# Scores and row maxima five units ahead, and 54 output projection products in the last two head pairs

### What does this kernel compute?

```python
latents = x @ W_down.T
keys = latents @ W_uk.T
values = latents @ W_uv.T
q = (x @ W_q.T)                       # 16 heads of 128
scores = einsum('bhqd,bhkd->bhqk', q, k) / sqrt(128)
attn = softmax(where(causal, scores, -inf))
ctx = einsum('bhqk,bhkd->bhqd', attn, v)
x = x + ctx @ W_o.T
# around it: x = x + 0.5 * moe(layernorm(x)), once before and once after
```

### What was edited?

Scores and row maxima are computed five units ahead of the context products instead of four. Pieces of the queries and ScalarE's and VectorE's work on them move by a few steps. The loops over three pairs on TensorE and ScalarE are written out. The last two pairs hold 54 projection products of token blocks 0 to 2, where the last pair held 18 of block 0. Blocks 0 and 1 lie in the two halves of the query bank (bank 7). Block 4's products of the first seven pairs stand before the wait for the last pair's context.

```diff
-    QUERY_PIECES = {4: (2, 0, 0, 2), 5: (2, 0, 2, 4), 6: (2, 0, 4, 6),
-                    9: (2, 1, 0, 2), 10: (2, 1, 2, 4), 1: (1, 1, 4, 6)}
+    SCORES_LEAD = 5
+    QUERY_PIECES = {3: (2, 0, 0, 2), 4: (2, 0, 2, 4), 5: (2, 0, 4, 6),
+                    8: (2, 1, 0, 2), 9: (2, 1, 2, 4), 10: (2, 1, 4, 6)}
+    FIRST_PIECES = {1: (1, 1, 0, 3), 2: (1, 1, 3, 6), 4: (2, 0, 0, 3), 5: (2, 0, 3, 6),
+                    8: (2, 1, 0, 2), 9: (2, 1, 2, 4), 10: (2, 1, 4, 6)}
-    OUT_BANK = [2, 0, 1, 7, 3, 2, 5, 4]
+    OUT_BANK = [7, 7, 2, 0, 1, 3, 5, 4]
+        def score_bank(i, j):
+            return bank[(i * UNITS + j) % TURN]
+        def out_of(n):
+            return bank[OUT_BANK[n]][:, n % 2 * D:(n % 2 + 1) * D]
...
# SyncE
-                if i + 1 < NP:
+                if 0 < i < NP - 1:
                     move_queries(i + 1, 0)
...
                 sp.dma_start_transpose(far_pT, far_parts).then_inc(far_turned, 16)
+                if i == 0:
+                    move_queries(1, 0)
# GpSimd
             def split_second_queries(i):
                 pool.wait_ge(u_moved[1], i * 64)
                 pool.wait_ge(u_taken, i)
+                pool.wait_ge(u_lo, i * 2 + 1)
# ScalarE
+            def attention_step(i, j):
                 if not beyond(i, j + 3):
-                    exponent(i, r, j + 3)
-                if j == 7 and not beyond(i + 2, 0):
-                    split_queries(i + 2, 0)
-                if j == 2 and not beyond(i + 1, 0):
-                    take_queries(i + 1)
+                    exponent(i, j + 3)
                 if not beyond(i, j + 2) and (j + 2) % UNITS != AFAR:
                     split(i, j + 2)
+                if i == 0 and j == 2:
+                    take_queries(1)
+                if j == 5 and not beyond(i + 2, 0):
+                    split_queries(i + 2, 0)
+                if j == 10 and not beyond(i + 2, 0):
+                    take_queries(i + 2)
...
-            with act.Fori(0, NP // TURN) as turn:
-                for r in range(TURN):
-                    for j in range(1, UNITS + 1):
-                        attention_step(turn * TURN + r, r, j)
-            for i in range(NP // TURN * TURN, NP - 1):
+            for i in range(NP - 1):
                 for j in range(1, UNITS + 1):
-                    attention_step(i, i, j)
+                    attention_step(i, j)
# VectorE
-                if not beyond(i, j + 4):
-                    row_max(i, j + 4)
-                if j == 7 and not beyond(i + 2, 0):
+                if not beyond(i, j + SCORES_LEAD):
+                    row_max(i, j + SCORES_LEAD)
+                if j == 6 and not beyond(i + 2, 0):
                     split_queries(i + 2, 0)
...
             row_max(0, 3)
+            row_max(0, 4)
...
             def add_attention(n):
-                dve.wait_ge(attn_ps, n + 1)
+                dve.wait_ge(attn_ps, max(n, 1) + 1)
# TensorE
-                if not beyond(i, j + 4):
-                    scores(i, r, j + 4)
-                if j in QUERY_PIECES:
+                if not beyond(i, j + SCORES_LEAD):
+                    scores(i, j + SCORES_LEAD)
+                if j in (QUERY_PIECES if i else FIRST_PIECES):
                     piece_of_queries(i, j)
...
-            scores(0, 0, 3)
+            scores(0, 3)
+            scores(0, 4)
             pe.wait_ge(lat_ready, 1)
             pe.wait_ge(m_lo, 4)
-            pe.wait_ge(u_lo, 3)
-            queries(1, 1, 0, 4)
-            attention_step(0, 0, 0)
-            with pe.Fori(0, NP // TURN) as turn:
-...
+            attention_step(0, 0)
+            for i in range(NP - 2):
                 for j in range(1, UNITS + 1):
-                    attention_step(i, i, j)
+                    attention_step(i, j)
...
+            pe.wait_ge(u_taken, NP - 1)
+            for j in range(1, UNITS + 1):
+                if 3 <= j <= 7:
+                    pe.wait_ge(cT_early, 16 * 2 * (j - 2))
+                    project(0, j - 3, j - 2)
+                if 6 <= j <= 9:
+                    project(1, j - 6, j - 5)
+                attention_step(NP - 2, j)
-            ahead = {UNITS - 4: (0, 2), UNITS - 3: (2, 3), UNITS - 2: (3, 4), UNITS - 1: (4, NP - 2)}
+            ahead = {1: (1, 4, 5), 3: (0, 5, 6), 4: (1, 5, 6), 6: (2, 0, 2), 7: (2, 2, 3), 8: (2, 3, 5), 9: (2, 5, 6)}
             for j in range(1, UNITS):
-                if j == min(ahead):
-                    pe.wait_ge(cT_early, 16 * 2 * (NP - 2))
                 if j in ahead:
-                    project(0, *ahead[j])
-                attention_step(NP - 1, NP - 1, j)
-            for n in range(1, HB):
-                project(n, 0, NP - 2)
+                    n, first, until = ahead[j]
+                    pe.wait_ge(cT_early, 16 * 2 * max(until, 5))
+                    project(n, first, until)
+                attention_step(NP - 1, j)
+            project(HB - 1, 0, NP - 2)
             pe.wait_ge(cT_mid, 16 * 2)
+            project(HB, 0, NP - 1)
             pe.wait_ge(cT_last[0], 16 * 2)
             for n in range(HB):
                 project(n, NP - 2, NP)
...
-                if n == HB + 1:
-                    pe.wait_ge(x_added[1], 1)
-                project(n, 0, NP)
+                project(n, NP - 1 if n == HB else 0, NP)
```

More of the change, by code:

```diff
@@ L81, in bass_macaron_moe_mla_moe @@
     LAT_BANK = [2, 1]
-    FIRST_QUERY_BANK = [4, 0]
-    OUT_BANK = [2, 0, 1, 7, 3, 2, 5, 4]
+    FIRST_QUERY_BANK = {(0, 0): 4, (0, 1): 0}
+    OUT_BANK = [7, 7, 2, 0, 1, 3, 5, 4]
     x_d = x_in.rearrange("b s d -> (b s) d").rearrange("(n p) d -> p n d", p=P)
@@ L312, in turned, with query_bank @@
             return sum(k % UNITS != AFAR for k in range(j + 1))
-        def score_bank(r, j):
-            return bank[(r + j) % TURN]
+        def score_bank(i, j):
+            return bank[(i * UNITS + j) % TURN]
+        def out_of(n):
+            return bank[OUT_BANK[n]][:, n % 2 * D:(n % 2 + 1) * D]
+        def query_bank(i, t):
+            return bank[FIRST_QUERY_BANK.get((i, t), QUERY_BANK)]
         def beyond(i, j):
-            return isinstance(i, int) and i * UNITS + j >= NP * UNITS
+            return i * UNITS + j >= NP * UNITS
         @block.sync
@@ L623, in take_queries, with exponent @@
                 act.wait_ge(u_ps, i * 2 + 2)
-                nc.scalar.copy(u_raw[:, :], bank[QUERY_BANK][:, :]).then_inc(u_taken, 1)
+                nc.scalar.copy(u_raw[:, :], query_bank(i, 1)[:, :]).then_inc(u_taken, 1)
             def split_queries(i, t):
-                if not (isinstance(i, int) and i == 0):
+                if i > 0:
                     act.wait_ge(u_moved[t], i * 64)
-                if not (isinstance(i, int) and i < 2):
+                if i > 1:
                     act.wait_ge(u_lo, i * 2)
                 act.wait_ge(u_ps, i * 2 + (t + 1))
-                nc.scalar.copy(stage[:, 0, tokens(t)], bank[FIRST_QUERY_BANK[t] if isinstance(i, int) and i == 0 else QUERY_BANK][:, :]).then_inc(u_hi, 1)
-            def exponent(i, r, j):
+                nc.scalar.copy(stage[:, 0, tokens(t)], query_bank(i, t)[:, :]).then_inc(u_hi, 1)
+            def exponent(i, j):
                 u = j % UNITS
@@ L642, in exponent @@
                     cols = slice(at, at + P * (q + 1))
-                    last = nc.scalar.activation(far_prob[:, cols] if u == AFAR else prob[:, u % 2, cols], score_bank(r, j)[:, cols], ACT.Exp,
+                    last = nc.scalar.activation(far_prob[:, cols] if u == AFAR else prob[:, u % 2, cols], score_bank(i, j)[:, cols], ACT.Exp,
                                                 bias=nmax[:, u, n:n + 1], scale=-1.0)
@@ L649, in split @@
                 nc.scalar.copy(pT_hi[:, j % 2, :], bank[3 + j % 2][:, :]).then_inc(pThi_ready, 1)
-            def attention_step(i, r, j):
+            def attention_step(i, j):
                 if not beyond(i, j + 3):
-                    exponent(i, r, j + 3)
-                if j == 7 and not beyond(i + 2, 0):
-                    split_queries(i + 2, 0)
-                if j == 2 and not beyond(i + 1, 0):
-                    take_queries(i + 1)
+                    exponent(i, j + 3)
                 if not beyond(i, j + 2) and (j + 2) % UNITS != AFAR:
                     split(i, j + 2)
+                if i == 0 and j == 2:
[4 more added lines that the diff above has]
+                    take_queries(i + 2)
             def split_latents(t):
@@ L675, in _ @@
             split_fold(2)
-            exponent(0, 0, 0)
-            exponent(0, 0, 1)
+            exponent(0, 0)
+            exponent(0, 1)
             split_fold(3)
             split(0, 0)
-            exponent(0, 0, 2)
+            exponent(0, 2)
             split_queries(1, 0)
-            attention_step(0, 0, 0)
-            with act.Fori(0, NP // TURN) as turn:
-                for r in range(TURN):
-                    for j in range(1, UNITS + 1):
-                        attention_step(turn * TURN + r, r, j)
```

(62 more changed lines are left out.)

### What did one profiled run look like?

How to read it: one execution, slowest core, us unless ns; L and a number is a source line. 1 busy time by engine, 2 the same in 40 slices (tenths; PEclk the granted TensorE clock), 3 DMA queues, 4 the chain that set the end, 5 groups by cost and what they waited for, 6 DMA issues and landing times.

```text
span 240.8 us, 6921 instructions
## 1 busy us (share of the span) xinstructions
PE 226.4 (94%) x2440; PEld 162.5 (67%) x2460; DVE 196.5 (82%) x591; ACT 155.1 (64%) x309; POOL 116.4 (48%) x179
## 2 busy tenths in 40 slices
PE   8799999999599999999999999999989999999995
PEld 2555469946377676776775867767767888865474
DVE  3988799987669989989899898998999637368793
ACT  2667873855378778787887788878878500344660
POOL 8342776692124676647746676468472400300320
PEclk9999999999889999999999999999999999999999
DMA  6999974011121418338264173432724140000005
GB/s 227 273 384 313 184 140 90 4 44 43 35 55 48 87 32 115 80 80 98 44 131 87 34 121 65 93 88 50 124 46 90 32 58 0 3 0 1 3 1 174
DMA packets 51587, 21.53 MB, mean 89 GB/s; under 512 B 42268, under 2 KB 51304, under 8 KB 51304
## 3 DMA queue, kind: packets, MB, share of 16 engines
q1 hardware_dynamic: 50360, 20.01, 38.1%
q10 hardware_dynamic: 1200, 1.18, 1.4%
HBM read 7.55 MB, written 1.05 MB: 36 GB/s over the span
## 4 chain that ended last, share of the span: by engine, by line
PE 38%; DVE 32%; issue 12%; ACT 10%; POOL 4%; DMA 1%; ACTq 1%; DVEq 0%; POOLq 0%
PE bank L1067 12%; DVE bank L901 11%; PE bank L1360 8%; DVE pT_lo L908 6%; ACT prob L643 4%; PE bank L1175 3%; ACT pT_hi L649 3%; DVE nmax L901 3%; PE bank L1258 2%; DVE craw L916 2%; PE bank L1266 2%; POOL wo_lo L466 2%; PE bank L1285 2%; DMA X<-in_L_attn_x_dram 1%; PE bank L1229 1%
## 5 line engine op out<-in xcount | busy, mean ns | idle before, releaser
L643 ACT ACTIVATE prob<-bank,nmax 128x384 f32<-128x384 f32 (+3 forms) x120 | 57.1, 517 | 24.5 <-DVE nmax L901 24.4
L901 DVE CUSTOM_DVE_ANT_0 bank<-bank,maskneg 128x384 f32<-128x384 f32 (+3 forms) x128 | 60.6, 506 | 1.9 <-PE bank L1258 1.9
L908 DVE TENSOR_TENSOR pT_lo<-bank,pT_hi 128x512 f16<-128x512 f32 x72 | 49.1, 681 | 9.9 <-ACT pT_hi L649 9.9
L649 ACT CAST pT_hi<-bank 128x512 f16<-128x512 f32 x72 | 42.9, 595 | 5.2 <-PE bank L1266 5.0
L1266 PE MATMUL bank<-ident,prob 128*128 128x128 f32 x288 | 45.9, 282 | 0.1
L1285 PEld LDWEIGHTS bank<-lat,pT_hi 128*128 128x128 f16 x288 | 26.8, 96 | 21.9 <-DVE pT_lo L908 16.5
L1285 PE MATMUL bank<-lat,pT_hi 128*128 128x65 bf16 x288 | 34.4, 194 | 3.8 <-DVE pT_lo L908 3.1
L478 POOL TENSOR_TENSOR cst<-craw,rsum 128x256 f32<-128x256 f32 x30 | 18.4, 612 | 38.2 <-DVE rsum L921 38.2
L1258 PE MATMUL bank<-latT_lo,wqo 128*128 128x384 bf16 (+3 forms) x128 | 34.4, 302 | 0.9
L1286 PE MATMUL bank<-lat,pT_hi 128*128 128x64 bf16 x288 | 34.3, 196 | 0.0
L1287 PE MATMUL bank<-lat,pT_lo 128*128 128x65 bf16 x288 | 34.0, 193 | 0.0
(11 more groups left out here) (192 smaller groups left out, 502.3 us busy)
## 6 DMA issues: line engine op xcount, KB each, us to landing
wqo<-stage SPq DMA_DIRECT2D x64, 64.0 KB, 2.0
wqo<-in_L_attn_W_o_dram SPq DMA_DIRECT2D x2, 1024.0 KB, 6.5
wqo<-in_L_attn_W_q_dram SPq DMA_DIRECT2D x1, 2048.0 KB, 13.1
out_dram<-X SPq DMA_DIRECT2D x8, 128.0 KB, 1.8
X<-in_L_attn_x_dram ACTq DMA_DIRECT2D x1, 512.0 KB, 6.4
cT<-in_L_attn_W_uk_dram SPq DMA_DIRECT2D x1, 512.0 KB, 15.1
cT<-in_L_attn_W_uv_dram SPq DMA_DIRECT2D x1, 512.0 KB, 10.2
cT<-in_L_ffn_w_dram SPq DMA_DIRECT2D x1, 384.0 KB, 4.6
```

Of the source, the lines that this page charges most:

```text
L643: last = nc.scalar.activation(far_prob[:, cols] if u == AFAR else prob[:, u % 2, cols], score_bank(r, j)[:, cols], ACT.Exp, bias=nmax[:, u ...
L649: nc.scalar.copy(pT_hi[:, j % 2, :], bank[3 + j % 2][:, :]).then_inc(pThi_ready, 1)
L901: last = nc.vector.tensor_tensor_reduce(out=src[:, at:at + P * (q + 1)], in0=src[:, at:at + P * (q + 1)], in1=maskneg[:, SEQ - P * (q + 1) ...
L908: nc.vector.tensor_tensor(pT_lo[:, j % 2, :], bank[3 + j % 2][:, :], pT_hi[:, j % 2, :], ALU.subtract).then_inc(pTlo_ready, 1)
```

### How fast was the old version?

| | before |
|---|---|
| median of 3 runs | 242.39 us (241.07 to 242.46) |
| profiled execution, time / span | 242.55 us / 240.8 us |
| TensorE busy | 226.4 us (94%) |
| VectorE busy | 196.5 us (82%) |
| ScalarE busy | 155.1 us (64%) |
| GpSimd busy | 116.4 us (48%) |
| chain that ended last | PE 38%, DVE 32%, issue 12%, ACT 10% |
| granted TensorE clock, mean | 0.993 |

### What was predicted before the run?

The prediction took VectorE and TensorE as nearly full, with a wait ring between VectorE and ScalarE setting the attention step. It summed 242.4 - 3.6 - 3.9 + 1.0 = 235.9 us, range 232.3 to 239.6 us.

### What happened to the run time?

Run time went up by 0.81%.

| | before | changed |
|---|---|---|
| median | 242.45 us (20 runs) | 244.18 us (20 runs) |
| ratio, 95% interval | | 1.0081 (1.0059 to 1.0104) |
| span of the profiled execution | 240.8 us | 242.3 us |
| TensorE / VectorE busy | 226.4 / 196.5 us | 223.9 / 199.0 us |

The change makes the kernel 0.8% slower.

What follows compares the result with a forecast made beforehand.

Steps and rivals of the forecast that it cites:

- The step that failed: Attention pairs: maxima ready earlier remove most of VectorE's 1.3 us wait per pair; half taken, 0.6 us, 3.6 us over six.
- The rival: Attention scores: TensorE stalls 0.8 us per pair for exponentials, last pairs lengthen 3.0 us, 246.3 us; chance 0.05 (over 1% slower).
- The reason against it: Score banks in the attention stage: three banks still allow three steps for scores, maximum and exponential; no separate size.
- Tail: Projections alone at the end: 36 products leave at 0.109 us each, saving 3.9 us; last transposing DMAs should stay covered.
- Given back in the last two pairs: Last two pairs: idle room for only part of the 54 projection products placed there, so 1.0 us is added back.
- Written-out loops bring nothing: Loops over pairs: unrolling gains nothing, as the pairs show no bubble at the loop's turn.

### Why was the prediction wrong?

The prediction said 235.9 us (232.3 to 239.6), faster; 244.18 us was measured, slower than before by 0.8%. One step failed and carried the miss.

**The step that failed: an exponential finds its maximum ready, so VectorE's wait for the pT_hi copy goes and a pair is 0.6 us shorter, 3.6 us in all.** The first half came true: ScalarE's wait for maxima fell from 24.4 to 2.5 us over the span. The second did not. VectorE's wait for pT_hi grew from 9.9 to 12.5 us, a steady pair went from 15.90 to 16.98 us, and TensorE's waits in it from 0.33 to 1.64 us. The main cause of the slower time is the lead of five: with four, and all the rest of the change in place, the kernel took 236.74 us (ratio to before 0.9779), 7.4 us less than the changed kernel, with a pair of 15.62 us. Lead five alone in the kernel before took 243.06 us (ratio 1.0006, no difference that shows), with a pair of 16.09 us. So it costs 7.4 us only together with the rest of the change, and even alone it did not give the 0.6 us a pair: ScalarE's wait only moved from the maxima to TensorE's transposes (5.0 to 25.0 us).

What joins them is order within two engines. With three score banks and a lead of five, TensorE must wait for the exponential of unit j + 2 before it writes the scores of unit j + 5, and the context products and transposes stand behind that wait. The change also moved ScalarE's two query copies from ahead of a pT_hi copy to behind it, so right ahead of the exponential that TensorE waits for. Transposes, pT_hi copy, query copy, exponential, scores and context products then follow one another in a closed ring, 3.20 us for two steps. With only the copies put back ahead of the pT_hi copy the changed kernel took 238.82 us, with a pair of 16.07 us and 2.71 us for the same two steps; with only the query and context products put ahead of the waiting scores it took 238.54 us, with 15.99 us. Either opens the ring, and neither makes lead five better than four. So the order of the copies is the larger part of the loss, 5.4 of 7.4 us; how the remaining 2.0 us come about was not parted. With only the query products ahead of the scores it took 242.01 us and kept both long waits. The copies put behind the pT_hi copy in the kernel before with lead five took 245.86 us, 2.8 us more than without that, though only 0.27 us in a steady pair against 0.91 us. The sign was borne out; why the size differs, and why 1.6 us of the loss lie in the first pair and between pairs 6 and 7, is not explained.

The Trainium skill, TensorE: Matmul & The Clock Gate, section "Step-by-step: what each phase is for", says that only weight loads are pulled ahead, while "the MATMULs themselves stay in program order". The changed kernel's trace agrees: the pT_lo block of the next context products was written by 116.55 us (start 115.86, 0.69 long), and they began at 117.41 us, behind scores that had waited until 116.96 us:

```profile
115.86 0.69 DVE L920 TENSOR_TENSOR pT_lo<-bank,pT_hi 128x512 f16<-128x512 f32 x1 [0.82 <-ACT pT_hi L663]
116.96 0.28 PE L1270 MATMUL bank<-latT_hi,wqo 128*128 128x256 bf16 x1 [0.88 <-ACT prob L657]
117.41 0.19 PE L1298 MATMUL bank<-lat,pT_hi 128*128 128x65 bf16 x1
```

**The rival had the mechanism.** The prediction's strongest case against itself, with a chance of 0.05 for a slower kernel, was that scores five ahead wait, ahead of the context products, for the exponential two units ahead. It priced this at 0.8 us a pair, and at 3.0 us what the inserted projections add in the last two pairs, 246.3 us in all. The waits were 1.64 us a pair, the pair 1.08 us longer, and the last two pairs 1.7 us longer (14.50 to 16.17 us for pair 6 to 7, and 7.17 to 7.23 us from there). It had no word of the copies' place, and that its time comes within 2.1 us is in part luck, as it left out 3.27 us at the start. The reason against it, that three banks still allow three steps, counted steps but did not follow the order of TensorE's and ScalarE's queues around them.

**Tail: right.** 36 output projection products leaving the end at 0.109 us each were to give 3.9 us. The projections alone went from 16.37 to 12.45 us, 3.92 us, and run in one piece in the chain of waits, so the transposing DMAs stayed covered.

**Given back in the last two pairs: 1.0 us predicted for the 54 products put there, too small.** With lead four, where TensorE doesn't wait for exponentials at the scores, the stretch from pair 5 to pair 6 is 0.39 us longer than before and the next one 1.81 us. In the first of them TensorE also waits 1.53 us once for the copy u_raw, since the projections of blocks 0 and 1 take over the bank of the queries (1.17 us in the changed kernel). How much of the 2.2 us is this wait and how much the products was not parted.

**Left out of the sum: the start.** The first context copy comes 3.27 us earlier in the changed kernel (3.78 us with lead four). Ahead of the loops, four query products stood behind a wait of 2.95 us for the split of the queries before them, and they no longer do; in the profiled execution TensorE's clock no longer falls there either. The kernel before:

```profile
63.55 0.59 PE L1229 MATMUL bank<-xT_hi,Mq_hi 128*128 128x512 f16 x2 [2.95 <-DVE stage L890]
```

About 1.3 us of the 3.27 us are the clock, by runs of the kernel before at full and at lower clock (241.26 and 242.58 us); the rest, about 2.0 us, goes with the wait.

**Written-out loops bring nothing: not contradicted.** In the kernel before, with the loop, the first context copies of pairs 1 to 5 follow one another at 15.90 us throughout, across the turn of the loop too. Loops written out alone were not run.

So the measured terms are -3.92 us for the tail, -3.27 us at the start, +6.95 us from pair 0 to pair 6 where -3.6 us in all pairs was predicted, +1.67 us from pair 6 to 7 and +0.06 us behind it. They add up to the +1.49 us between the spans.

### What carries over to other kernels?

A deeper software pipeline over the same number of buffers removes a wait at one end and adds one at the other. Before deepening it, write down for each in-order engine what stands behind the new wait, and walk the ring copy by copy; counting free buffers in steps isn't enough. When a change has several parts, try the small one alone and left out: here leaving it out turned a kernel 0.8% slower than before into one 2.2% faster. Where a side copy has to go in somewhere, put it ahead of an operation whose input isn't ready yet, not ahead of the one that another engine waits for.

### What did the runs show of the hardware?

In the profiled executions TensorE's granted clock fell in a stretch of waits ahead of the loops in the kernel before, and not in the changed kernel. The windows of both from 58 to 70 us (busy us of TensorE first, the granted clock third from the end), before and then changed:

```profile
58.00:62.00 4.00, 2.60 (x18) 1.64 (x16) 3.29 (x11) 2.99 (x7) 1.76 (x2) 1.00 0.00 0
62.00:66.00 4.00, 2.45 (x20) 1.69 (x21) 2.07 (x7) 1.52 (x4) 0.00 (x0) 0.84 0.22 52
66.00:70.00 4.00, 3.95 (x32) 2.87 (x32) 2.07 (x7) 2.36 (x5) 0.00 (x0) 0.73 0.43 84
```

```profile
58.00:62.00 4.00, 3.03 (x20) 1.75 (x18) 3.29 (x11) 2.99 (x7) 1.77 (x2) 1.00 0.00 0
62.00:66.00 4.00, 3.66 (x36) 2.70 (x37) 3.88 (x15) 3.35 (x8) 0.00 (x0) 1.00 0.51 105
66.00:70.00 4.00, 3.89 (x55) 2.87 (x54) 3.55 (x12) 3.40 (x8) 1.47 (x2) 1.00 0.12 30
```

After 2.60 us busy of 4, and with 2.45 us busy in the next 4 and a wait of 2.95 us among them, the clock was partly at the lower of its levels from 62 to 70 us, 1.2 instead of 2.4 GHz (0.84 and 0.73 of full speed on average). With 3.03 and 3.66 us busy, and 1.31 us as the longest wait, it stayed full. The Trainium skill, TensorE: Matmul & The Clock Gate, section "What's actually happening", says that the clock gate follows how busy TensorE has been recently; the two traces agree.

The same program doesn't always get the same clock. Of 26 further runs of the kernel before, 8 had a mean granted clock of 0.999 or 1.000 and took 241.04 to 241.90 us; 17 had 0.992 or 0.993 and took 242.46 to 243.20 us, 1.3 us more by the medians (241.26 and 242.58 us). One had 0.986 and took 244.26 us. Of the changed kernel's 20 runs 18 kept the full clock (244.12 to 244.20 us) and 2 had 0.993 (245.95 and 245.96 us). So with the full clock in both, the change costs about 2.9 us (244.17 against 241.26 us) where the medians of all runs say 1.7 us: part of the loss is hidden by a clock that falls more seldom.
